# Joined partial tiles, another order of the maxima and value products by pairs of steps in a causal attention

### What does this kernel compute?

```python
def reference(x, Wq, Wk, Wv, Wo, W_base, b_base, W_router, lora_A, lora_B):
    xn = _layernorm(x)                      # x: (2, 2048, 1024), f32
    return x + attn(xn, Wq, Wk, Wv, Wo) + ffn(xn, W_base, b_base, W_router, lora_A, lora_B)

def attn(h):                                # 32 query heads, 8 key heads, 32 wide
    q, k, v = heads(h @ Wq.T), heads(h @ Wk.T), heads(h @ Wv.T)
    q, k = rope(q), rope(k)
    k, v = repeat(k, 4, axis=1), repeat(v, 4, axis=1)
    logits = einsum('bhqd,bhkd->bhqk', q, k) / sqrt(32)
    logits = where(tril, logits, finfo.min)
    out = einsum('bhqk,bhkd->bhqd', softmax(logits), v)
    return merge(out) @ Wo.T
...
```

### What was edited?

A tile that crosses the diagonal was made as a "rest" (whole columns of it) and a "diagonal" (the 128 by 128 square of each of four heads, with the mask added by a product with the identity). Both are one "part" now: its square and the rest lie side by side in one bank, and the mask is added to the square's columns alone. For the logits (`st`), where the four heads share the keys as the stationary operand, one matmul covers all heads of a bank; for the maxima (`sm`) each head keeps its own matmul, of the full width. A chunk had 11 such banks in either ring and has 11 after it. For `st` its 28 logit matmuls and 4 mask products become 11 and 11, for `sm` 28 and 4 become 16 and 11.

The table of the maxima is made anew. The uses made before the first logits of group 0 fall from 86 to 25; group 0 then makes 197 uses beside its logits (a group has 144), group 1 makes 148, and the lead grows to 0.56 of a group.

Value products and sums are issued at the end of every second step of keys, for both steps: values of t and t + 1, then the sums that were due at either.

```diff
--- before.py
+++ after.py
@@ -393,11 +393,8 @@
 def max_banks(i):
 
     banks = [("whole", i, h, c) for c in range(i // PER) for h in range(GQ)]
-    rest = i % PER
-    per = {0: 0, 1: GQ, 2: 2, 3: 1}[rest]
-    if per:
-        banks += [("rest", i, h, per) for h in range(0, GQ, per)]
-    return banks + [("diagonal", i, 0, GQ)]
+    per = PER // (i % PER + 1)
+    return banks + [("part", i, h, per) for h in range(0, GQ, per)]
 
 
 def step_banks(c, j):
@@ -405,9 +402,8 @@
     a = j - PER * c
     if a < 0:
         return [("whole", c, j, h, 1) for h in range(GQ)]
-    per = {0: 1, 1: 2, 2: GQ}.get(a)
-    banks = [("rest", c, j, h, per) for h in range(0, GQ, per)] if per else []
-    return banks + [("diagonal", c, j, 0, GQ)]
+    per = PER // (PER - a)
+    return [("part", c, j, h, per) for h in range(0, GQ, per)]
 
 
 STEPS = [(c, j) for c in range(CH) for j in range(PER * (c + 1))]
@@ -463,7 +459,8 @@
 LOW_AFTER = {(n + 1) % N_USES: n for n, use in enumerate(ORDER) if use[0] == "turn"}
 
 
-LEAD, TURN_GAP, PIECE_FIXED = 0.58, 0.02, 145
+TURN_GAP, PIECE_FIXED = 0.02, 145
+SLACK, LEAD, LEAD_GROWS = 0.05, 0.56, 0.06
 
 
 def q_from(t):
@@ -474,19 +471,33 @@
 
 def max_schedule():
 
-    wide = [{"turn": 0, "rest": use[1] % PER * P * use[-1]}.get(use[0], BANK) for use in ORDER]
-    cost = [w + PIECE_FIXED if w else 0 for w in wide]
+    wide = [(use[1] % PER + 1) * P * use[-1] if use[0] == "part" else BANK for use in ORDER]
+    cost = [0 if use[0] == "turn" else w + PIECE_FIXED for w, use in zip(wide, ORDER)]
     cost[-1] = TURN_GAP * sum(cost)
-    at = [(sum(cost[:n]) + (n == N_USES - 1) * cost[n]) / sum(cost) - LEAD for n in range(N_USES)]
+    at = [(sum(cost[:n]) + (n == N_USES - 1) * cost[n]) / sum(cost) for n in range(N_USES)]
     other = [BANK + (b in ENDS) * 2 * (BANK - q_from(t)) for b, (t, _) in enumerate(BANKS)]
     done = [sum(other[:b]) / sum(other) for b in range(NB)]
-    table = {}
-    for nxt in (0, 1):
-        for n, use in enumerate(ORDER):
-            if 0 <= at[n] + nxt < 1:
-                b = max(x for x in range(NB) if done[x] <= at[n] + nxt)
-                table.setdefault(b, []).append((nxt, n, use))
-    return table, sum(x < 0 for x in at)
+    knots = [(done[max(0, STARTS[FIRST_STEP[c]] - AHEAD - 1)], at[ORDER.index(("turn", c))] + SLACK) for c in range(CH)]
+    lead = knots[-1][1] - knots[-1][0]
+
+    def reached(x):
+
+        if x >= knots[-1][0]:
+            return x + max(lead, min(LEAD, lead + LEAD_GROWS * (x - knots[-1][0])))
+        c = max(c for c in range(CH) if knots[c][0] <= x)
+        (x0, y0), (x1, y1) = knots[c:c + 2]
+        return y0 + (y1 - y0) * (x - x0) / (x1 - x0)
+
+    wanted = [(g, n) for g in range(GROUPS) for n in range(N_USES)]
+    head, table, k = [], {}, 0
+    for g in range(GROUPS):
+        for b in range(NB):
+            while k < len(wanted) and wanted[k][0] + at[wanted[k][1]] <= reached(g + done[b]):
+                mine = head if g == 0 and b == 0 else table.setdefault((g, b), [])
+                mine.append(wanted[k])
+                k += 1
+    assert k == len(wanted)
+    return table, head
 
 
 USES, HEAD = max_schedule()
@@ -514,10 +525,12 @@
 ADDED, SUMMED = sum_schedule()
 ADDS = sorted(ADDED)
 SUMS = [x for t in sorted(SUMMED) for x in SUMMED[t]]
-EVENTS = [e for t in range(NS) for e in [("weigh", t)] + [("sum", x) for x in SUMMED.get(t, [])]]
+BURSTS = {t + 1: (t, t + 1) for t in range(0, NS, 2)}
+EVENTS = [e for burst in BURSTS.values() for e in
+          [("weigh", t) for t in burst] + [("sum", x) for t in burst for x in SUMMED.get(t, [])]]
 NE = len(EVENTS)
 CHUNK_SUMS = [[x for x in SUMS if STEPS[x][0] == c] for c in range(CH)]
-NORM_AT = [next(t for t in range(NS) if CHUNK_SUMS[c][-1] in SUMMED.get(t, [])) + 1 for c in range(CH - 1)]
+NORM_AT = [next(t for t in range(NS) if CHUNK_SUMS[c][-1] in SUMMED.get(t, [])) // 2 * 2 + 2 for c in range(CH - 1)]
 HALVES_AT = [t + 2 for t in NORM_AT]
 LOADS = 7
 
@@ -561,7 +574,7 @@
         k_st = [s.sb(f"k_st{u}", [P, SEQ], F32R) for u in range(2)]
         v_st = [s.sb(f"v_st{u}", [P, KTILES, HD], F32) for u in range(2)]
         probs = s.sb("probs", [P, NP, GQ, BANK], F32)
-        mx = s.sb("mx", [P, PER, GQ, CH + 1], F32)
+        mx = s.sb("mx", [P, PER, GQ, CH], F32)
         stage = s.sb("stage", [P, 2 * PER, P], F32)
         m_hi = s.sb("m_hi", [GQ, 2, BANK], F32R)
         m_lo = s.sb("m_lo", [GQ, 2, BANK], F32R)
@@ -614,9 +627,8 @@
 
         def uses_at(g, u, b):
 
-            for nxt, n, use in USES.get(b, []):
-                if not (nxt and is_last(g)):
-                    yield g + nxt, (u + nxt) % 2, n, use
+            for to, n in USES.get((g, b), []):
+                yield to, to % 2, n, ORDER[n]
 
         def bank_ahead(g, u, b):
 
@@ -668,8 +680,8 @@
                                  o[:, c % 2, :].bitcast(F32)).then_inc(o_out[c % 2], 16)
 
             load(0, 0)
-            for n, use in enumerate(ORDER[:HEAD]):
-                turned(0, 0, n, use)
+            for g, n in HEAD:
+                turned(g, g % 2, n, ORDER[n])
 
             def body(g, u):
                 if not is_last(g):
@@ -739,14 +751,8 @@
             def exponential(g, u, b):
                 t, (kind, c, j, h, per) = BANKS[b]
                 q0 = q_from(t)
-                if kind == "diagonal":
-                    out = probs[:, t % NP, :, q0:q0 + P]
-                    src = st[:, b % RING, :].rearrange("p (h q) -> p h q", h=GQ)
-                elif kind == "rest":
-                    out = probs[:, t % NP, h:h + per, q0 + P:BANK]
-                    src = st[:, b % RING, 0:per * (BANK - q0 - P)].rearrange("p (h q) -> p h q", h=per)
-                else:
-                    out, src = probs[:, t % NP, h, :], st[:, b % RING, :]
+                out = probs[:, t % NP, h:h + per, q0:BANK]
+                src = st[:, b % RING, 0:per * (BANK - q0)].rearrange("p (h q) -> p h q", h=per)
                 act.wait_ge(st_ok, NB * g + b + 1)
                 if b == STARTS[t]:
                     old = NE * g + left(t - NP) if t >= NP else NE * (g - 1) + left(t - NP + NS)
@@ -807,16 +813,13 @@
                 if kind == "whole":
                     mm = pe.matmul(sm[:, at, :], q_st[u][0:MROW, h0, rows], k_st[u][0:MROW, x * BANK:(x + 1) * BANK],
                                    start=True, stop=True)
-                elif kind == "rest":
-                    w, k0 = i % PER * P, i // PER * BANK
-                    for k in range(x):
-                        mm = pe.matmul(sm[:, at, k * w:(k + 1) * w], q_st[u][0:MROW, h0 + k, rows],
-                                       k_st[u][0:MROW, k0:k0 + w], start=True, stop=True)
                 else:
-                    for h in range(GQ):
-                        pe.matmul(sm[:, at, h * P:(h + 1) * P], q_st[u][0:MROW, h, rows], k_st[u][0:MROW, rows],
+                    k0, k1 = i // PER * BANK, (i + 1) * P
+                    part = sm[:, at, 0:x * (k1 - k0)].rearrange("p (h k) -> p h k", h=x)
+                    for h in range(x):
+                        pe.matmul(part[:, h, :], q_st[u][0:MROW, h0 + h, rows], k_st[u][0:MROW, k0:k1],
                                   start=h == 0, stop=False, skip_group_check=True)
-                    mm = pe.matmul(sm[:, at, :], identb[:], masks[:, 0].rearrange("p h k -> p (h k)"),
+                    mm = pe.matmul(part[:, :, k1 - k0 - P:k1 - k0], identb[:], masks[:, 0, 0:x, :],
                                    start=False, stop=True, skip_group_check=True)
                 mm.then_inc(sm_ok, 1)
 
@@ -833,17 +836,11 @@
                 if kind == "whole":
                     mm = pe.matmul(st[:, at, :], keys, q_st[u][0:KROWS, h0, c * BANK:(c + 1) * BANK],
                                    start=True, stop=True)
-                elif kind == "rest":
-                    w = BANK - q0 - P
-                    for k in range(per):
-                        mm = pe.matmul(st[:, at, k * w:(k + 1) * w], keys,
-                                       q_st[u][0:KROWS, h0 + k, c * BANK + q0 + P:(c + 1) * BANK],
-                                       start=True, stop=True)
                 else:
-                    for h in range(GQ):
-                        pe.matmul(st[:, at, h * P:(h + 1) * P], keys, q_st[u][0:KROWS, h, j * P:(j + 1) * P],
-                                  start=h == 0, stop=False, skip_group_check=True)
-                    mm = pe.matmul(st[:, at, :], identb[:], masks[:, 1].rearrange("p h q -> p (h q)"),
+                    part = st[:, at, 0:per * (BANK - q0)].rearrange("p (h q) -> p h q", h=per)
+                    pe.matmul(part, keys, q_st[u][0:KROWS, h0:h0 + per, c * BANK + q0:(c + 1) * BANK],
+                              start=True, stop=False, skip_group_check=True)
+                    mm = pe.matmul(part[:, :, 0:P], identb[:], masks[:, 1, 0:per, :],
                                    start=False, stop=True, skip_group_check=True)
```

(29 more changed lines are left out.)

### What did one profiled run look like?

How to read it: one execution, slowest core, us unless ns; L and a number is a source line. 1 busy time by engine, 2 the same in 40 slices (tenths; PEclk the granted TensorE clock), 3 DMA queues, 4 the chain that set the end, 5 groups by cost and what they waited for, 6 DMA issues and landing times. The chain is left out here.

```text
span 3914.7 us, 58800 instructions
## 1 busy us (share of the span) xinstructions
PE 3749.4 (96%) x22684; PEld 2645.1 (68%) x22904; DVE 2151.5 (55%) x4033; ACT 1420.0 (36%) x2592; POOL 1779.2 (45%) x714
## 2 busy tenths in 40 slices
PE   8999997999999999999999999999997899999999
PEld 6888886555555555555555555555553899999999
DVE  4444444767666677676676677776771322222322
ACT  2111110355555555555555555555555100000000
POOL 1111211457657657657757666766766011101110
PEclk9999997799999999999999999999999899999999
DMA  3333334211220220220220220220202422222221
GB/s 139 108 110 102 102 101 103 49 44 34 60 55 17 60 55 18 60 55 18 60 55 17 60 60 12 60 60 12 60 17 60 139 66 86 86 76 74 86 86 49
DMA packets 272789, 252.13 MB, mean 64 GB/s; under 512 B 56648, under 2 KB 208712, under 8 KB 272464
## 3 DMA queue, kind: packets, MB, share of 16 engines
q1 hardware_dynamic: 264272, 248.94, 22.4%
q10 hardware_dynamic: 8320, 0.52, 0.1%
HBM read 151.88 MB, written 96.47 MB: 63 GB/s over the span
## 5 line engine op out<-in xcount | busy, mean ns | idle before, releaser
L720 POOL TENSOR_TENSOR p_probs<-p_probs 128x2048 f32<-128x2048 f32 (+3 forms) x384 | 1438.3, 3746 | 789.8 <-PE p_o L854 402.4
L924 DVE TENSOR_REDUCE p_mx<-p_sm 128x1 f32<-128x512 f32 (+3 forms) x2240 | 1414.6, 671 | 630.9 <-PE p_sm L808 376.6
L754 ACT ACTIVATE p_probs<-p_st 128x512 f32<-128x512 f32 (+1 forms) x2240 | 1197.7, 588 | 1029.9 <-PE p_st L834 579.8
L808 PE MATMUL p_sm<-p_k_st,p_q_st 96*128 96x512 f32 x1536 | 655.7, 454 | 40.2 <-DVE p_mx L924 38.4
L834 PE MATMUL p_st<-p_q_st,p_k_st 98*128 98x512 f32 x1536 | 621.4, 433 | 2.9 <-ACT p_probs L754 2.9
L854 PE MATMUL p_o<-p_probs,p_v_st 128*32 128x512 f32 (+3 forms) x5120 | 607.8, 547 | 2.6 <-ACT p_probs L754 2.4
L808 PEld LDWEIGHTS p_sm<-p_k_st,p_q_st 96*128 96x128 f32 x1536 | 296.9, 194 | 321.7 <-DVE p_mx L924 221.9
L1114 POOL TENSOR_TENSOR p_res<-p_x,p_bias 128x1024 f32<-128x1024 f32 x32 | 76.7, 2397 | 744.8 <-DMA out_dram<-p_res 699.5
L834 PEld LDWEIGHTS p_st<-p_q_st,p_k_st 98*128 98x128 f32 x1536 | 294.8, 193 | 135.2 <-ACT p_probs L754 68.7
L220 POOL TENSOR_TENSOR p_rot<-p_by_cos,p_by_sin 128x1280 f32<-128x1280 f32 x32 | 94.8, 2963 | 481.7 <-DVE p_by_sin L363 481.7
L93 PE MATMUL p_qkv<-p_w_hi,p_xt_hi 128*128 128x512 f32 x768 | 309.4, 403 | 2.5 <-DVE p_xt_lo L349 2.5
(11 more groups left out here) (127 smaller groups left out, 4426.8 us busy)
## 6 DMA issues: line engine op xcount, KB each, us to landing
p_q_st<-q_halves SPq DMA_DIRECT2D x192, 256.0 KB, 6.0
p_x<-in_L_attn_hidden_states SPq DMA_DIRECT2D x64, 512.0 KB, 4.6
q_halves<-p_f_hi SPq DMA_DIRECT2D x32, 512.0 KB, 3.3
q_halves<-p_f_lo SPq DMA_DIRECT2D x32, 512.0 KB, 4.1
o_halves<-p_o_hi SPq DMA_DIRECT2D x64, 256.0 KB, 2.0
o_halves<-p_o_lo SPq DMA_DIRECT2D x64, 256.0 KB, 2.0
p_o_hi<-o_halves SPq DMA_DIRECT2D x32, 512.0 KB, 4.2
p_o_lo<-o_halves SPq DMA_DIRECT2D x32, 512.0 KB, 5.3
```

Source lines behind the costliest of these rows:

```text
L720: pool.tensor_tensor(total, total, probs[:, t % NP, :, q0:BANK], ALU.add).then_inc(add_ok, 1)
L754: act.activation(out, src, ACT.Exp, scale=SM_SCALE).then_inc(p_ok, 1)
L808: mm = pe.matmul(sm[:, at, :], q_st[u][0:MROW, h0, rows], k_st[u][0:MROW, x * BANK:(x + 1) * BANK], start=True, stop=True)
L924: dve.tensor_reduce(out, src, AX.X, ALU.max).then_inc(piece_used, 1)
```

### What were the times without the change?

| what | before |
|---|---|
| median of 3 runs | 3923.13 us (3919.79 to 3923.93) |
| profiled execution, its own time | 3916.52 us |
| span of the profile | 3914.7 us |
| PE, matmuls busy | 3749.4 us (96%), 22684 instructions |
| PEld, weight loads busy | 2645.1 us (68%), 22904 instructions |
| DVE (VectorE) busy | 2151.5 us (55%) |
| ACT (ScalarE) busy | 1420.0 us (36%) |
| POOL (GpSimd) busy | 1779.2 us (45%) |
| reduction of one maxima use (L924), mean | 671 ns |
| exponential of one bank (L754), mean | 588 ns |

### What happened to the run time?

Slower: a run takes 2.2% more time than it did.

The changed kernel takes 4010.12 us (median of 4 runs, 4001.76 to 4014.45) against 3923.53 us before: a ratio of 1.022, 95% interval 1.0205 to 1.0234. It is slower by 87 us. The profiled execution took 4006.94 us, its span is 4005.2 us.

The account below looks back on a forecast made before the run. The prediction took TensorE to bound the kernel from about 720 to 3000 us. Savings of 130, 64 and 20 us (gross 214) and 130 us given back made 3923 - 214 + 130, about 3840 us, range 3760 to 3910.

Parts of the forecast that it names:

- TensorE bounds the attention: From about 720 us to 3000 us the kernel is bound by TensorE, in sixteen groups of some 142 us.
- Joining tiles saves 130 us: Per 512-query chunk, 29 of 56 short matmuls go and 14 mask products come: 2.0 us saved, 130 us in all.
- Pairs save 64 us: Value-product bursts for two steps halve forty visits to the narrow products: 20 x 0.2 us, 64 us in all.
- The shorter head saves 20 us: 25 instead of 86 uses remove about 60 slow pieces before group 0; some TensorE work returns there: 20 us.
- The late slot costs 130 us: Later sums free probability slots late, so ScalarE's exponentials start late: some 0.9 us lost nine times per group, 130 us.
- VectorE adds little: VectorE, 0.69 us a piece with three banks, idles at long bursts' ends, but ScalarE's waits give it time; little added.
- The clock was left at full speed: The sum had no term for TensorE's clock falling in the attention; half clock appeared only for the head's pieces.
- The way to slower, 4000 us by both releases: ScalarE's slot and VectorE's banks cost about 1.6 us behind each of 20 bursts: some 4000 us; slower had chance 0.09.

### Why was the prediction wrong?

The forecast was 3840 us, faster; the kernel took 4010 us. The main cause of the loss is the work in pairs of steps: with it undone and the joined tiles and the new table kept, the kernel took 3923 us, as before the change. Two things carry the 87 us, and they overlap. The sum of the rows comes at the end of a long burst and frees a slot of the probabilities late, so that ScalarE begins its exponentials late; two more slots brought the kernel from 4010 to 3924 us. And TensorE's clock is at half for 229 us instead of 79 us without the pairs (48 us before the change); at 0.42 us for each us at half clock, as two groups of the kernel before give it, that is some 63 of the 87 us, an estimate.

The falls of the clock come behind waits of 0.9 to 2 us of TensorE, most of them behind VectorE's 2.5 us normalisation, which leaves the three banks of the maxima full. These waits are older than the change: 43.5 us of 1500 us before it, 59.1 us without the pairs, 51.2 us in the changed kernel. The pairs made the clock fall behind more of them. The normalisation spread between the reductions alone brought 4010 to 3902 us; with ten slots as well the kernel took 3842 us. So ten slots are worth 86 us (61 us on top of the spread normalisation), and the spread 108 us (83 us on top of ten slots), of which an unknown part could be had without the change.

Between forecast and measurement lie 170 us. Joined tiles, new table and shorter head were to bring 150 us and brought none; the pairs were to cost 130 - 64 = 66 us net and cost 87 us. That split holds in this order, tiles and table first. In the other order the pairs cost 12 us and tiles and table on top of them 74 us, so the first term is the larger miss either way.

Step by step:

- *TensorE bounds the attention.* Right in kind, but its work was not all that set the period: before the change already 55 us of the 1500 us from 1100 us on were recorded waits for other engines.
- *Joining tiles saves 130 us.* This step failed. Without the pairs, joined tiles and new table together gave 3923 us, no gain. TensorE's busy time at full clock fell by 2.6 us a group (137.58 to 134.99 us), about 42 us in all, and its waits grew by as much, from 5.4 to 8.2 us a group. The prediction took 0.144 us for a 128-wide product from a row of busy time, where the starts lie 0.10 us apart, and gave the 14 added masks of a chunk no price of their own: one of 128 columns costs 0.12 us in a run of parts and up to 0.2 us between whole tiles. A chunk of logits kept its 4.2 us, give or take 0.2.
- *Pairs save 64 us.* About right. They always came with the waits, so no run measures it alone, but the kernel with ten slots against the one without pairs, with the half clock taken out of both, gives some 50 us as an estimate. That the kernel with both remedies is 82 us below the one without pairs measures something else, since the spread normalisation removes waits that the latter has too.
- *The shorter head saves 20 us.* The sign was right, about 9 us by the end of group 0.
- *The late slot costs 130 us.* The mechanism was right, the size too large: 86 us. It reached TensorE in part by a way that was not foreseen: ScalarE makes the turned maxima late too, and TensorE waits 2.0 us for them once a group, where it waited 0.9 us without the pairs and at most 0.7 us with ten slots.
- *VectorE adds little.* As to what the pairs add, its waits bear this out: TensorE waits for VectorE's reductions no longer than without the pairs (51.2 against 59.1 us). What was missed is that the clock falls behind these waits, and that they were worth removing: spread, the normalisation gave back 108 us. VectorE's mean load does not show this, since it is one job of 2.5 us in front of a ring of three banks.
- *The clock was left at full speed.* It was not in the sum at all, and half clock grew from 48 to 229 us: 76 us at the price above. It does not come by itself: with the normalisation spread it fell to 75 us.
- *The way to slower, 4000 us by both releases.* The time that it named is what came, in part by luck. It counted 214 us gained, of which 150 did not come, and 1.6 us lost behind each of 20 bursts, where waits of 0.9 to 2 us came at five places of a group and half clock did the rest.

The Trainium skill, "TensorE: Matmul & The Clock Gate", in the section "A second HAM failure mode: psum-queue depth-cycling", tells of a bf16 kernel in which frequent small idle times between groups of matmuls that cycle through PSUM banks make the clock swing between its two levels. This trace agrees in part: after a wait of 1.45 us for a bank of the maxima the granted clock is 0.56 and 0.50 in the next two windows of 3 us. But the waits here are few and long, five in a group of 150 us, and without the pairs 29 of 39 such waits had no fall.

The Trainium skill, "Perfetto Trace Analysis", in the section "Identifying the Most-Contended Engine", warns that a matmul's busy share does not show how near TensorE is to its limit, and names instead the arithmetic done against the peak and the share of weight loads. Here the busy share of matmuls was 96% before and 94% after, with 87 us lost; weight loads went from 68% to 63%, in part because the change makes 960 fewer.

Three things stay open. Why the clock falls behind a wait with the pairs, and mostly not behind one as long without them, is not shown: with values in pairs but sums and normalisation where they had stood, the kernel took 3973 us, with 229 us at half clock. On the old tiles and table the pairs lost only 12 us, with no wait for the reductions over 0.7 us; which of the two, tiles or table, brings the longer waits back was not separated. And the normalisation was not spread in the kernel before or in the one without pairs, so what it is worth there is unknown.

### What carries over to other kernels?

Before work is batched, list every engine that the batch's last event releases, and what each does first with it. Give a ring that is freed late as many slots as the batch delays it. An engine at two thirds load can still hold up a ring of three banks if it starts a 2.5 us job there; put such a job between the short ones that free the ring. But look for such a wait in the kernel before as well, before it is put down to the change: a remedy that helps does not show what caused the loss. Price a small matmul by the distance between starts in a run, mask products too. Where a trace has groups with the same waits at either level of the clock, their difference prices the clock.

### What did the runs show of the hardware?

- A product of the identity with a mask of 128 columns (bf16) delayed what came behind it by 0.12 us in a run of parts, half of what a bare 512-column product takes (0.235 us).
- 10.2 us at half clock made a group of the kernel before 4.3 us longer (147.4 against 143.1 us), with the same waits; in the kernel without pairs 17.1 us made it 7.5 us longer (150.8 against 143.3 us).
- The falls to half clock in the changed kernel came beside waits of TensorE of more than 0.9 us, but such waits often had none: beside a normalisation, 35 of 39 before the change, 29 of 39 without pairs, 24 of 51 in the changed kernel.
- Where no wait between 1100 and 2600 us was longer than 0.7 us the clock fell too (99 us at half clock with both remedies, 96 us with the pairs alone).
- The period took the same value in group after group: about 150.1 us in the changed kernel up to 2360 us, 143.4 us with the normalisation spread from 1730 us on, 140.0 us with ten slots as well.
